# Quantising joined with the up projection, with the row statistics taken in the attention

### What is the reference?

```python
x = x + attention(layernorm(x), ctx, mask, ...)          # 16 heads of 128, 4 key/value groups
xn = layernorm(x).reshape(-1, 512)                       # 2048 tokens
def fp8_matmul(x2d, w):
    scale_x = max(max(abs(x2d)) / 448, 1e-6)
    scale_w = max(max(abs(w)) / 448, 1e-6)
    x8 = (x2d / scale_x).astype(float8_e4m3fn)
    w8 = (w / scale_w).astype(float8_e4m3fn)
    return (x8 @ w8.T) * (scale_x * scale_w)
h = fp8_matmul(xn, w_fc)                                 # 512 -> 2048, "up"
h = square(relu(h))
x = x + fp8_matmul(h, w_proj)                            # 2048 -> 512, "down"
```

### Which lines change?

The stage that quantises and the stage of the up projection become one, which goes by groups of 512 tokens. ScalarE computes each tile twice, once scaled by the quantiser's factor (v) and once as a magnitude times 2^20 (u); VectorE rounds with two operations of the form that the down projection has already, a DMA transposes each rounded tile, and the groups after the first are prepared between the ReLUs of the group before. The order of the matmuls changes from blocks of the hidden width to groups of tokens, with 8 PSUM banks in turn. The statistics of each row, and its maximum and minimum, are computed in the attention behind the add that makes a tile final; the last iterations of VectorE's program there are written out in place of the loop. The largest magnitude of the normalised rows is worked out from the row extremes.

```diff
 def stage_attention(...):
...
     ITS = NKV * B
+    LAST_G = ITS - B
...
                 def add_output(it, i):
                     dve.wait_ge(y_ready, 4 * it + i + 1 + Y0)
-                    xt = X[:, it % B * TPB + i, :]
+                    t = it % B * TPB + i
+                    xt = X[:, t, :]
                     dve.tensor_tensor(xt, bank_y[:, :], xt, ALU.add).then_inc(x_added, 1)
+                    if isinstance(it, int) and it >= LAST_G:
+                        dve.wait_ge(x_added, 4 * it + i + 2)
+                        dve.bn_stats(stats[:, t, :], xt)
+                        dve.tensor_reduce(edges[:, 0, t:t + 1], xt, AX.X, ALU.max)
+                        dve.tensor_reduce(edges[:, 1, t:t + 1], xt, AX.X, ALU.min)
...
-                iterations(dve, turns)
+                turns(0, True, False, True)
+                with dve.Fori(1, LAST_G + 1) as it:
+                    turns(it, True, True, True)
+                for it in range(LAST_G + 1, ITS - 1):
+                    turns(it, True, True, True)
+                turns(ITS - 1, True, True, False)
...
-class Rounding:
...
-def stage_quantise(nc, X, xqT, w8_fc, w8_ff, scales, ident_bf):
...
+BIG = 2.0 ** 20
+LEAST = 2.0 ** 14
+def stage_up(nc, X, R, stats, edges, r_top, w8_ff, scales):
...
+    NG = TOK // 512
+    BANKS = 8
+    SL = 3
...
+        v = [m.sb(f"v{j}", [P, C], F32) for j in range(SL)]
+        u = [m.sb(f"u{j}", [P, C], F32) for j in range(SL)]
+        xq = [m.sb(f"xq{j}", [P, C], BF16) for j in range(2)]
...
+            @block.sync
+            def _(sp):
+                sp.dma_start(w_fc[:, :, :].rearrange("p k f -> p (k f)"), w8_ff[:, 0:KC * FF]).then_inc(w_loaded, 16)
+                for t in range(NT):
+                    sp.wait_ge(q_ready, t + 1)
+                    sp.dma_start_transpose(xqT[:, :, t * P:(t + 1) * P], xq[t % 2][:, :]).then_inc(turned[t % 2], 16)
+
             @block.tensor
             def _(pe):
+                pe.wait_ge(w_loaded, 16)
+                for g in range(NG):
                     for j in range(2):
+                        pe.wait_ge(turned[j], 16 * TPB // 2 * (g + 1))
+                    for f in range(FFC):
+                        n = FFC * g + f
+                        if n >= BANKS:
+                            pe.wait_ge(r_ready, n - BANKS + 1)
                         for k in range(KC):
+                            ins = pe.matmul(bank[n % BANKS][:, :], w_fc[:, k, f * P:(f + 1) * P],
+                                            xqT[:, k, g * 512:(g + 1) * 512], start=(k == 0), stop=(k == KC - 1))
+                        ins.then_inc(z_ready, 1)
 
             @block.scalar
             def _(act):
+                act.wait_ge(var_ready, 1)
+                act.activation(rstd[:, :], rstd[:, :], ACT.Sqrt).then_inc(root_ready, 1)
+                act.wait_ge(scale_ready, 5)
+
+                def scaled(t):
+                    if t >= SL:
+                        act.wait_ge(q_ready, t - SL + 1)
+                    act.activation(v[t % SL][:, :], X[:, t, :], ACT.Identity, scale=rstd[:, t:t + 1], bias=shift[:, t:t + 1])
+                    act.activation(u[t % SL][:, :], X[:, t, :], ACT.Abs, scale=big_rstd[:, t:t + 1],
+                                   bias=big_shift[:, t:t + 1]).then_inc(v_ready, 1)
+
+                def relu(g, f):
+                    n = FFC * g + f
+                    act.wait_ge(z_ready, n + 1)
+                    act.activation(R[:, f, g * 512:(g + 1) * 512], bank[n % BANKS][:, :], ACT.Relu,
+                                   scale=s1[:, 0:1]).then_inc(r_ready, 1)
+
+                for t in range(TPB):
+                    scaled(t)
+                for g in range(NG):
+                    for f in range(FFC):
+                        if f % TPB == 0 and g + 1 < NG:
+                            scaled(TPB * (g + 1) + f // TPB)
+                        relu(g, f)
 
             @block.vector
             def _(dve):
+                done = Steps(dve, step)
+                for t in range(NT):
+                    done.mark(dve.bn_aggr(mv[:, t, :], stats[:, t, :]))
+                done.wait()
+                dve.tensor_scalar(rstd[:, :], mv[:, :, 1], LN_EPS, None, ALU.add).then_inc(var_ready, 1)
+                dve.wait_ge(root_ready, 1)
+                done.mark(dve.reciprocal(rstd[:, :], rstd[:, :]))
+                done.wait()
+                done.mark(dve.scalar_tensor_tensor(shift[:, :], mv[:, :, 0], -1.0, rstd[:, :], ALU.mult, ALU.mult))
+                done.mark(dve.tensor_tensor(edges[:, :, :], edges[:, :, :],
+                                            rstd[:, :].unsqueeze(1).to_broadcast([P, 2, NT]), ALU.mult))
+                done.wait()
+                done.mark(dve.tensor_tensor(edges[:, :, :], edges[:, :, :],
+                                            shift[:, :].unsqueeze(1).to_broadcast([P, 2, NT]), ALU.add))
+                done.wait()
+                dve.tensor_reduce(x_top[:, :], edges[:, :, :].rearrange("p a t -> p (a t)"), AX.X, ALU.max,
+                                  apply_absolute_value=True).then_inc(x_top_ready, 1)
+                dve.wait_ge(x_all_ready, 1)
+                done.mark(dve.tensor_scalar(scales[:, 2:3], x_top_all[:, :], 1.0 / FP8_MAX, 1e-6, ALU.mult, ALU.max))
+                done.wait()
+                done.mark(dve.reciprocal(inv[:, :], scales[:, 2:3]))
+                dve.tensor_tensor(s1[:, :], scales[:, 2:3], scales[:, 0:1], ALU.mult).then_inc(scale_ready, 1)
+                done.wait()
+                dve.tensor_scalar(big_rstd[:, :], rstd[:, :], inv[:, 0:1], BIG, ALU.mult, ALU.mult).then_inc(scale_ready, 1)
+                dve.tensor_scalar(big_shift[:, :], shift[:, :], inv[:, 0:1], BIG, ALU.mult, ALU.mult
+                                  ).then_inc(scale_ready, 1)
+                dve.tensor_scalar(rstd[:, :], rstd[:, :], inv[:, 0:1], None, ALU.mult).then_inc(scale_ready, 1)
+                dve.tensor_scalar(shift[:, :], shift[:, :], inv[:, 0:1], None, ALU.mult).then_inc(scale_ready, 1)
+
+                def shifted(t):
+                    dve.wait_ge(v_ready, t + 1)
+                    dve.scalar_tensor_tensor(v[t % SL][:, :], u[t % SL][:, :], LEAST, v[t % SL][:, :],
+                                             ALU.max, ALU.add).then_inc(t_ready, 1)
+
+                def rounded(t):
+                    dve.wait_ge(t_ready, t + 1)
+                    if t > 1:
+                        dve.wait_ge(turned[t % 2], 16 * (t // 2))
+                    dve.scalar_tensor_tensor(xq[t % 2][:, :], u[t % SL][:, :], LEAST, v[t % SL][:, :],
+                                             ALU.max, ALU.subtract, reverse1=True).then_inc(q_ready, 1)
+
+                def largest(n):
+                    g, f = n // FFC, n % FFC
+                    dve.wait_ge(r_ready, n + 1)
+                    dve.tensor_reduce(part[:, n:n + 1], R[:, f, g * 512:(g + 1) * 512], AX.X, ALU.max
+                                      ).then_inc(part_ready, 1)
+
+                for t in range(TPB):
+                    shifted(t)
+                    rounded(t)
+                for n in range(NG * FFC):
+                    g, f = n // FFC, n % FFC
+                    if g + 1 < NG and f % TPB == 1:
+                        shifted(TPB * (g + 1) + f // TPB)
+                    largest(n)
+                    if g + 1 < NG and f % TPB == 1:
+                        rounded(TPB * (g + 1) + f // TPB)
                 dve.wait_ge(part_ready, NG * FFC)
+                dve.tensor_reduce(x_top[:, :], part[:, :], AX.X, ALU.max).then_inc(top_ready, 1)
 
             @block.gpsimd
             def _(pool):
+                pool.wait_ge(x_top_ready, 1)
+                pool.partition_all_reduce(x_top_all[:, :], x_top[:, :], P, bass.bass_isa.ReduceOp.max
+                                          ).then_inc(x_all_ready, 1)
                 pool.wait_ge(top_ready, 1)
+                pool.partition_all_reduce(r_top[:, :], x_top[:, :], P, bass.bass_isa.ReduceOp.max).then_inc(all_ready, 1)
                 pool.wait_ge(all_ready, 1)
...
-                stage_quantise(nc, X, xqT, w8_fc, w8_ff, scales, ident_bf)
-                stage_up(nc, xqT, w8_fc, R, r_top, scales)
+            stage_up(nc, X, R, stats, edges, r_top, w8_ff, scales)
```

More of the change, by code:

```diff
@@ L87, in one_behind, with stage_setup @@
     second(count - 1, 1)
-def stage_setup(nc, ident, ident_bf, time_row):
+def stage_setup(nc, ident, time_row):
     made = nc.alloc_semaphore("setup_made")
@@ L96, in _ @@
             pool.memset(ident[:, :], 0.0).then_inc(made, 1)
[L97 to L101, removed]
+            pool.wait_ge(made, 1)
+            pool.affine_select(out=ident[:, :], in_=ident[:, :], compare_op=ALU.not_equal, fill=1.0, base=0,
+                               pattern=[[-1, P]], channel_multiplier=1).then_inc(made, 1)
             pool.iota(time_row[:, :], [[1, S]], base=0, channel_multiplier=0,
```

(115 more changed lines are left out.)

### Where does the old version spend its time?

One profiled execution on the slowest core, in us unless ns is written; L12 is line 12 of the kernel. 1 busy time (PEld: TensorE's weight loads), 2 busy tenths in 40 slices (PEclk: granted clock), 3 DMA queues, 4 the chain that ended last, 5 costly groups with the idle time before them and its releaser, 6 DMA issues. The chain is left out here.

```text
span 1749.1 us, 32770 instructions
## 1 busy us (share of the span) xinstructions
PE 1400.0 (80%) x8464; PEld 747.8 (43%) x8465; DVE 1191.5 (68%) x2242; ACT 971.7 (56%) x1812; POOL 725.1 (41%) x586
## 2 busy tenths in 40 slices
PE   5969954699788894157999999999999998517677
PEld 2534444244333342024555555555555555203322
DVE  6986756688533323725787788778877877486698
ACT  3756654233223231137777777777777777154775
POOL 1007766610488843545653365336533631031000
PEclk9859955799899997559999999999999999757888
DMA  4128720742599985423755555555555556300111
GB/s 174 48 76 306 261 97 0 264 156 84 158 266 278 265 212 146 125 79 71 130 121 103 104 127 119 104 103 125 118 105 102 102 102 109 79 0 0 48 48 48
DMA packets 399627, 217.13 MB, mean 124 GB/s; under 512 B 352721, under 2 KB 365009, under 8 KB 395858
## 3 DMA queue, kind: packets, MB, share of 16 engines
q1 hardware_dynamic: 384226, 153.87, 38.3%
q0 software_dynamic: 8576, 50.34, 8.6%
q10 hardware_dynamic: 6768, 12.32, 2.3%
HBM read 85.26 MB, written 45.61 MB: 75 GB/s over the span
## 5 line engine op out<-in xcount | busy, mean ns | idle before, releaser
L1831 ACT ACTIVATE att_prob<-att_s,att_low 128x512 f32<-128x512 f32 x256 | 184.3, 720 | 166.6 <-DVE att_low L1896 166.0
L1905 DVE SCALAR_TENSOR_TENSOR att_p<-att_prob,att_inv,att_p 128x512 bf16<-128x512 f32 x256 | 230.4, 900 | 5.7 <-ACT att_p L1838 1.8
L1896 DVE CUSTOM_DVE_ANT_0 att_s<-att_bank_s,att_nmask 128x512 f32<-128x512 f32 x256 | 175.6, 686 | 57.8 <-PE att_bank_s L1734 55.5
L1748 PE MATMUL att_bank_o<-att_pT,att_V_hi 128*128 128x128 bf16 x2048 | 200.8, 220 | 4.7 <-DMA att_pT<-att_p 4.7
L1748 PEld LDWEIGHTS att_bank_o<-att_pT,att_V_hi 128*128 (+1 forms) x2048 | 168.9, 98 | 65.0 <-DMA att_pT<-att_p 6.1
L1748 PE MATMUL att_bank_o<-att_pT,att_V_lo 128*128 128x128 bf16 x1024 | 186.5, 220 | 0.0
L1838 ACT ACTIVATE att_p<-att_prob,att_inv 128x512 bf16<-128x512 f32 x256 | 181.0, 707 | 0.6 <-DVE att_inv L1901 0.4
L1985 POOL TENSOR_TENSOR att_q_lo<-att_qf,att_q_hi 128x512 bf16<-128x512 f32 x64 | 74.5, 1164 | 255.8 <-ACT att_q_hi L1825 255.8
L1088 PE MATMUL routed_gate_up<-routed_w_hi,routed_xT 128*128 x376 | 116.0, 391 | 19.7 <-DMA routed_xT<-slot_rows 10.1
L1713 PE MATMUL att_bank_q<-xnT_hi,att_wq_hi 128*128 (+1 forms) x256 | 99.0, 387 | 18.9 <-POOL att_wq_lo L2022 18.8
L1734 PE MATMUL att_bank_s<-KT_hi,att_q_hi 128*128 (+1 forms) x256 | 97.6, 381 | 15.0 <-DVE att_low L1896 15.0
(11 more groups left out here) (325 smaller groups left out, 3573.7 us busy)
## 6 DMA issues: line engine op xcount, KB each, us to landing
w_first<-w_table POOLq DMA_DIRECT2D x8, 1536.0 KB, 9.5
routed_w_f<-w_table POOLq DMA_DIRECT2D x8, 1536.0 KB, 8.3
slot_rows<-kv_zeros SPq DMA_DIRECT2D x47, 256.0 KB, 4.9
slot_out<-routed_y ACTq DMA_DIRECT2D x47, 256.0 KB, 4.3
ff<-w_ff SPq DMA_DIRECT2D x16, 512.0 KB, 5.8
shared_ff<-w_ff SPq DMA_DIRECT2D x32, 256.0 KB, 4.0
X<-x SPq DMA_DIRECT2D x4, 1024.0 KB, 9.2
wkv_v<-ctx_t SPq DMA_DIRECT2D x16, 256.0 KB, 2.6
```

The costliest lines, as they stand in the source:

```text
L1748: ins = pe.matmul(bank_o[h % 2][:, i * P:(i + 1) * P], V[a][:, it % 2 * TPB + k, :], pT[N % SLOTS_P][:, c * TPB + k, :], start=(k == 0 and ...
L1831: act.activation(prob[N % SLOTS_P][:, :], s[N % SLOTS_S][:, :], ACT.Exp, scale=-1.0, bias=low[:, N:N + 1], accum_out=total[:, N:N + 1]).th ...
L1896: dve.tensor_tensor_reduce(s[N % SLOTS_S][:, :], bank_s[N % 2][:, :], nmask[:, N % TPB, :], 1.0, 3.0e38, ALU.add, ALU.min, low[:, N:N + 1] ...
L1905: dve.scalar_tensor_tensor(p[N % SLOTS_P][:, 1, :], prob[N % SLOTS_P][:, :], inv[:, N:N + 1], p[N % SLOTS_P][:, 0, :], ALU.mult, ALU.subtr ...
```

### How fast was the old version?

| | before |
|---|---|
| time, median of 3 runs | 1761.16 us (1746.85 to 1787.13) |
| the profiled execution's time | 1751.48 us |
| its span | 1749.1 us |
| TensorE (PE) matmuls busy | 1400.0 us, 80% |
| VectorE (DVE) busy | 1191.5 us, 68% |
| ScalarE (ACT) busy | 971.7 us, 56% |
| GpSimd (POOL) busy | 725.1 us, 41% |

### What happened to the run time?

Run time went down by 1.3%.

| | before | after |
|---|---|---|
| time, median of 6 runs | 1765.95 us (1746.85 to 1787.27) | 1734.03 us (1729.16 to 1748.95) |
| ratio of the times | | 0.9871, 95% interval 0.9834 to 0.9909 |
| span of the profiled execution | 1749.1 us | 1738.4 us |
| attention: start of the first add of its 12th iteration's output to start of its last add | 169.2 us | 176.6 us |
| passes behind the last add | none | 1.9 us |

A forecast was written before the change was run, and what follows sets the result against it. One engine at a time was taken to bound the 130.5 us stretch; it becomes 19 + 3 x 21 + 15 = 97 us, plus 2, about 31 saved; about 10 lost in the attention leaves 21 saved: 1738 us, range 1708 to 1760.

The forecast's parts named there:

- The sums: Whole kernel: about 31 us saved from the attention's last add to the last maximum, about 10 lost in the attention, 21 saved.
- The attention's loss: Attention: VectorE's three added passes per tile spill over perhaps 3 us in each of three iterations; the end adds 2.
- The opening: Before the up projection's first matmul: small operations, four tiles scaled and rounded, and their transposes, about 19 us.
- The small operations: In the opening of the joined stage: small operations were to take 5 us of about 19.
- The four tiles and their transposes: In the opening: four tiles scaled and rounded, their transposes at perhaps 3 us each, within about 19 us.
- the two buffers for rounded tiles: In the opening: the four tiles' transposes were reckoned with only two buffers for the rounded tiles.
- The groups: Joined up projection: three groups at 21 us, a last one at 15, plus 2 for TensorE's lower clock at the start.
- the 21 us of a group: Each of three groups: ScalarE's ReLUs and four tiles take 17 us against TensorE's 14, plus about 4 at the border.
- The border: Between groups: about 4 us more, as the next group's fourth tile is rounded late, then transposed, before TensorE goes on.
- The last group: End of the up projection: runs at TensorE's 14 us, entered in the sum as 15.
- The slower case: VectorE stalls TensorE for whole iterations, lower clock through attention's last group and up projection: about 1800 us; slower by over 2%, 0.04.

### Why was the prediction right, and which of its steps were off?

**The main cause.** The kernel became faster because the serial work between the attention's last pass and the first matmul of the up projection shrank from 70.3 us (1519.0 to 1589.3 before) to 21.2 us (1537.7 to 1558.9 after): the opening up to the known scale from 27.2 to 11.0 us, and scaling, rounding and transposing ahead of the first matmul from 43.1 to 10.2 us. The matmuls and their maxima gave 20 us of this back (80.2 in place of 60.1 us), as 12 of the 16 tiles are now prepared among them. What of that is a gain, and what only moved, was told apart by rounding all tiles ahead of the matmuls: this took 99.5 us from the last pass to the last maximum, against 101.5 us in the changed kernel and 130.4 before. So the gain comes from two things that need no overlap with the matmuls. The opening took 27.2 us before and 10.9 in that run, since statistics and extremes are there already. And scaling, rounding and transposing all tiles took 43.1 us before (1546.3 to 1589.3) and 29.5 in that run (1580.0 to 1609.6). Here are VectorE's, GpSimd's and TensorE's timelines before, around the known scale, two pieces of the rounding and the first matmul:

```profile
1546.09 0.16 DVE L2139 RECIPROCAL quant_inv<-scales 128x1 f32<-128x1 f32 x1
1547.54 0.69 DVE L2069 TENSOR_SCALAR quant_e<-quant_v 128x1024 int32<-128x1024 int32 x1 [1.28 <-ACT quant_v L2063]
...
1563.15 0.69 DVE L2072 TENSOR_SCALAR quant_m<-quant_e 128x1024 bf16<-128x1024 f32 x1
1563.76 1.22 DVE L2081 TENSOR_TENSOR quant_xq<-quant_v,quant_m 128x1024 bf16<-128x1024 f32 x1
1565.01 2.50 DVE L2069 TENSOR_SCALAR quant_e<-quant_v 128x1024 int32<-128x1024 int32 x1
1567.55 0.69 DVE L2072 TENSOR_SCALAR quant_m<-quant_e 128x1024 bf16<-128x1024 f32 x1
```

```profile
1545.49 0.38 POOL L2151 PARTITION_ALL_REDUCE quant_top_all<-quant_top  x1 [76.97 <-DVE quant_top L2134]
1552.72 4.19 POOL L2077 TENSOR_TENSOR quant_v<-quant_v,quant_m 128x1024 f32<-128x1024 f32 x2 [6.85 <-issue]
...
1563.93 3.04 POOL L2077 TENSOR_TENSOR quant_v<-quant_v,quant_m 128x1024 f32<-128x1024 f32 x1 [1.36 <-DVE quant_m L2072]
```

```profile
1589.31 1.03 PE L2219 MATMUL up_bank<-xqT,w_fc 128*128 128x512 bf16 x2 [2.28 <-ACTq L2226]
```

A piece of two tiles cost VectorE 1.22 + 2.50 + 0.69 us, 4.4 us from piece to piece, and 6.85 us passed between GpSimd's all-reduce and its first rounding, 3.8 of them after VectorE's first factor was there. The bitwise operation took 0.69 us while GpSimd was quiet (at 1547.54) and 2.50 us beside GpSimd's addition (at 1565.01). The Trainium skill has a mechanism for this (SBUF — State Buffer, Who interferes with whom): a `tensor_scalar` can use the second port pair, which VectorE shares with GpSimd, and the loser waits for the whole instruction. The trace agrees in what it shows: the operation that started at 1565.01 ended 0.5 us after GpSimd's addition (1563.93 + 3.04). Two tiles in the new form, without GpSimd, took 3.2 us when all were rounded in one go. How the 13.6 us saved between the scale and the first matmul divide among the rounding, the transposes by DMA and the barrier that fell away was not tested apart.

Both halves of the change are needed for this gain. With the statistics moved alone no change of the time can be told (ratio 0.9982, 0.9942 to 1.0022): ScalarE's normalising passes stayed on the path, and the attention lost 8.7 us. With the stage joined alone the ratio was 0.9941 (0.9886 to 0.9997): 48 passes stood in the opening. By the traces the halves alone save 5.0 and 5.8 us, and together 19.6.

**The sums.** Forecast were 31 us saved in this stretch and 10 us lost in the attention; the traces show 28.9 and 9.3, and the ratio of the times says 23 us (16 to 29) for the forecast 21. Forecast was 1738 us, measured 1734.03. That these lie 4 us apart says little: the times of after spread over 20 us, and 21 us off the 1761.16 us of before would be 1740, so the 1738 does not quite follow from its own sum. The forecast also took TensorE as idle while the kernel before quantised; it transposed there, 8.3 us busy, which no term of the sum uses.

**The attention's loss** was forecast as 3 us in each of three iterations and 2 us at the end. The three iterations grew by 1.7, 4.3 and 1.7 us (7.4 us in all with the one ahead of them, which was 0.2 us shorter) and the end by 1.9. The reason given, that VectorE's added passes spill over, fits: VectorE, busy 32.5 of 43 us before, was busy 38 to 40, and TensorE's waits for VectorE in these last iterations rose from 6.2 to 10.1 us, those for the transposed probabilities from 4.7 to 7.3 us. With the passes taken out of the attention, and the written-out iterations with them, the loss was gone (169.2 us, as before); no run has the one without the other.

**The opening** was forecast at 19 us and took 21.2, by two errors that partly cancel. The small operations were put at 5 us and took 11.0. The missing term is the all-reduce on GpSimd, which came 6.3 us late; before, the statistics' passes hid this (with them back in the opening it came 0.55 us after it was asked for). With an unused all-reduce run ahead of it, at the attention's end, the wait was 0.5 us and the stretch 6.1 us shorter. The four tiles and their transposes were left about 14 us and took 10.2: of the transposes only the last stood on the path in full, 2.6 us, and the two buffers for rounded tiles held VectorE up by 0.4 us only.

**The groups** of 512 tokens were forecast at 3 x 21 + 15 + 2 = 80 us and took 80.2. That this agrees is luck, as the terms inside were wrong and cancelled. The step that failed is the 21 us of a group: 17 us of ScalarE plus 4 us at a border. ScalarE's work did not set the length of a group: a ReLU lasts 0.69 us, the forecast's term, but they overlapped and followed each other at 0.58 us; a tile took 1.42, which makes 15 us a group, and TensorE went through the 64 matmuls of a group without a wait, in 15.7 to 16.6 us. The border was under-sized: TensorE waited 4.8 us and then restarted at the lower clock, which the forecast counted once, at the start; after the first border the first 8 matmuls took 3.4 us where they take 1.7 at full clock. The last group, 15 us in the sum, took 17.4 for the same reason. With the next group's tiles prepared at the ReLUs 0, 2, 4 and 6 in place of 0, 4, 8 and 12, the matmuls took 62.6 us in place of 80.2 and the kernel 0.9785 of before (0.9738 to 0.9832). So the late fourth tile ate the whole gain of the overlap. The forecast said that the rounding is laid under the matmuls, and did not see that it pays for this in full at the borders.

**The slower case**, in which VectorE stalls TensorE so long that its clock falls in the attention's last group and in the up projection, did not come: the clock stayed at 1.00 in the attention's windows up to 1431 us and at 0.98 in the next (0.96 before).

### What carries over to other kernels?

Ask of an overlap when its last piece is ready, not only how much work it hides: here the same operations, with the fourth tile placed six ReLUs earlier, turned an overlap that gained nothing over rounding everything first into one that gained 16 us (83.6 against 99.5). When passes that seemed to cost time are taken away, look for what they hid, as the wait for GpSimd's first all-reduce here. Compare two traces by stretch, from one event to another, when a stage ahead of the change varies from run to run.

### What did the runs show of the hardware?

- GpSimd's change from elementwise work to an all-reduce cost about 6 us that no instruction shows: VectorE waited 6.3 us for it, and an unused all-reduce at the attention's end started 6.0 us after GpSimd's last operation. Once that one had run, the next was there after 0.48 us. The price passes while GpSimd waits: with 25 us of passes ahead of it, the all-reduce before came 0.55 us after it was asked for.
- On the way back, 6.85 us passed between an all-reduce and the next addition, 3.8 of them with its input there. With the statistics alone moved the input came 7.6 us after the all-reduce, and the addition started 0.1 us later.
- A VectorE operation (a `tensor_scalar` of 128x1024 int32) took 2.50 us beside a GpSimd addition and 0.69 us without.
- After 4.8 us without a matmul TensorE restarted at the lower clock (0.50); with idle times of 1.51 us and less between the groups the granted clock was 0.99 (1569.5 to 1628 us, tiles prepared earlier).
